# Two transpose and product steps of a batch's ending moved one step earlier in an attention kernel

### What does this kernel compute?

```python
q, k, v = heads(hs @ Wq.T + bq), heads(hs @ Wk.T + bk), heads(hs @ Wv.T + bv)
scores = einsum('bhqd,bhkd->bhqk', q, k) * SCALE
esc = einsum('bhqd,bhkd->bhqk', eq, ek) / sqrt(HD) * exp(-DECAY * |i - j|)
attn = softmax(scores + ENT * esc)
ctx = einsum('bhqk,bhkd->bhqd', attn, mixed)        # mixed: values turned by amplitude and phase
x1 = layernorm(hs + ctx @ Wo.T + bo) * ln_g + ln_b
x = layernorm(hs + x1)
x_q = fp8(bf16(x) / s_in); k_q = fp8(kernel / s_k)  # the ending's last part: quantize,
y = bf16((x_q @ k_q) * (s_in * s_k)) + bias         # product, scale, bias
out = layernorm(x + y)
```

### What was edited?

TensorE's transposes of the quantized rows go from step (13, 1) to (13, 0), and its FFN products from (13, 3) to (13, 2). ScalarE's copy goes from (13, 2) to (13, 1), and its scaled copy from (14, 0) to (13, 3). VectorE's program is as it was.

```diff
-        NORMED_AT, OUTPUT_AT, QUANTIZED_AT, FFN_AT = (3, 2), (5, 3), (13, 1), (13, 3)
+        NORMED_AT, OUTPUT_AT, QUANTIZED_AT, FFN_AT = (3, 2), (5, 3), (13, 0), (13, 2)
...
-                if (slot, j) == (13, 2):
+                if (slot, j) == (13, 1):
                     hold(act, c_pe, PE_C * b + 3)
                     nc.scalar.activation(xqT[:, :], MBh[:, 0:S], ACT.Copy).then_inc(c_act, 1)
-                if (slot, j) == (14, 0):
+                if (slot, j) == (13, 3):
                     hold(act, c_pe, PE_C * b + PE_C)
                     hold(act, c_act, ACT_C * b + 4)
                     product = MB[:, :].rearrange("p (t n) -> p t n", t=NT)
```

### What does the profiler show before the change?

How to read it: one execution, slowest core, us unless ns; L and a number is a source line. 1 busy time by engine, 2 the same in 40 slices (tenths; PEclk the granted TensorE clock), 3 DMA queues, 4 the chain that set the end, 5 groups by cost and what they waited for, 6 DMA issues and landing times. The chain is left out here.

```text
span 392.8 us, 6469 instructions
## 1 busy us (share of the span) xinstructions
PE 310.3 (79%) x2055; PEld 154.9 (39%) x2055; DVE 306.9 (78%) x868; ACT 194.0 (49%) x346; POOL 201.4 (51%) x265
## 2 busy tenths in 40 slices
PE   3827467398998999999878889989897989979701
PEld 1515223153543444454333434544353544334300
DVE  3997798178877777799795978899998879985385
ACT  1334300255665666665544655546554645468521
POOL 1368795373856666448464773263434423633042
PEclk9978656579999999999988999999999999999965
DMA  7268857875857657483935847556773820000000
GB/s 248 56 240 142 144 140 151 220 140 95 148 95 158 117 137 140 115 143 78 156 82 90 172 98 172 93 86 109 120 129 72 141 36 0 4 3 3 27 0 27
DMA packets 31524, 42.50 MB, mean 108 GB/s; under 512 B 6649, under 2 KB 24697, under 8 KB 31481
## 3 DMA queue, kind: packets, MB, share of 16 engines
q1 hardware_dynamic: 29538, 41.69, 52.2%
q10 hardware_dynamic: 1952, 0.40, 0.5%
HBM read 31.10 MB, written 10.49 MB: 106 GB/s over the span
## 5 line engine op out<-in xcount | busy, mean ns | idle before, releaser
L1200 DVE CUSTOM_DVE_ANT_0 sheet<-SB,sheet 128x512 f32<-128x512 f32 x256 | 169.0, 687 | 46.1 <-PE SB L490 27.1
L754 ACT ACTIVATE PT<-ST 128x512 f32<-128x512 f32 x248 | 141.6, 599 | 116.5 <-PE ST L531 80.3
L917 POOL TENSOR_TENSOR Rm<-sheet,mx 128x512 f32<-128x512 f32 x64 | 67.4, 1054 | 87.1 <-DVE mx L1200 57.1
L526 PE MATMUL ST<-id_sb,Rm 128*128 128x128 f32 x248 | 77.0, 310 | 21.8 <-ACT PT L754 13.5
L490 PE MATMUL SB<-Kst,Qst 96*128 96x256 bf16 (+1 forms) x192 | 64.2, 334 | 11.7 <-DVE mx L1200 11.7
L542 PE MATMUL CB<-PT,Vst 128*32 128x512 f32 x512 | 69.2, 613 | 0.4 <-ACT PT L754 0.4
L492 PE MATMUL SB<-Kst,Qst 96*128 96x256 bf16 (+1 forms) x192 | 63.2, 329 | 0.0
L526 PEld LDWEIGHTS ST<-id_sb,Rm 128*128 128x128 f32 x248 | 35.3, 142 | 54.0 <-ACT PT L754 35.8
L528 PE MATMUL ST<-Qst,Kst 99*128 99x384 bf16 (+2 forms) x186 | 52.1, 280 | 0.0
L531 PE MATMUL ST<-Qst,Kst 99*128 99x128 bf16 (+2 forms) x186 | 51.3, 276 | 0.0
L1190 DVE TENSOR_TENSOR sheet<-EB,fix_sb 128x512 f32<-128x512 f32 x64 | 44.1, 689 | 7.9 <-PE EB L475 2.4
(11 more groups left out here) (210 smaller groups left out, 384.0 us busy)
## 6 DMA issues: line engine op xcount, KB each, us to landing
stacks<-parts SPq DMA_DIRECT2D x16, 384.0 KB, 9.1
Kst<-stacks SPq DMA_DIRECT2D x32, 192.0 KB
Qst<-stacks SPq DMA_DIRECT2D x32, 192.0 KB
Kst<-stacks SPq DMA_DIRECT2D x32, 128.0 KB
Qst<-stacks SPq DMA_DIRECT2D x32, 128.0 KB
Kst<-stacks SPq DMA_DIRECT2D x32, 64.0 KB
Qst<-stacks SPq DMA_DIRECT2D x32, 64.0 KB
stacks<-Rm SPq DMA_DIRECT2D x4, 384.0 KB, 3.6
```

The lines of the kernel that those rows point to most:

```text
L526: s = mm(bank[:, tile], Rm[:, rm_slot(b, c, j), t, :], id_sb[:, :], start=True, stop=True, is_transpose=True)
L754: nc.scalar.activation(PT[:, t % 2, j, :], turned_bank(b, c, 4 * t + j)[:, :], ACT.Exp).then_inc(exp_ready, 1)
L917: nc.gpsimd.tensor_tensor(Rm[:, rm_slot(b, c, j), :, :], scored_diag[j % 2], m, ALU.subtract).then_inc(rm_ready, 1)
L1200: v.tensor_tensor_reduce(out=scored(j % 2, t), in0=score_bank(4 * j + t)[:, :], in1=window(t), scale=1.0, scalar=NEG, op0=ALU.add, op1=ALU ...
```

### What were the times without the change?

| what | value |
|---|---|
| time, median of 3 | 394.65 us (394.48 to 396.75) |
| profiled execution: its own time | 394.65 us |
| profiled execution: span | 392.8 us |
| TensorE matmul busy | 310.3 us (79%) |
| VectorE busy | 306.9 us (78%) |
| ScalarE busy | 194.0 us (49%) |
| GpSimd busy | 201.4 us (51%) |
| mean granted clock of TensorE | 0.914 |
| L1200 on VectorE, 256 times | 169.0 us, mean 687 ns |

### What did the forecast say?

The change was taken to act only in slot 13, through hand-overs between TensorE and VectorE. Terms of +1.0, -0.5 and 0 us for the second, first and third endings gave +0.5 on 394.65: 395.2 us, range 393.8 to 397.0.

### What happened to the run time?

Run time went up by 0.85%.

The kernel takes 399.31 us (median of 10, 397.16 to 402.26) against 397.0 us for the kernel before in the same comparison (median of 10, 394.48 to 397.79). The ratio is 1.0085, with a 95% interval of 1.0054 to 1.0114: slower by 3.4 us, 2.1 to 4.5. It is the ratio of the means, 399.88 us over 32 executions of the changed kernel (those ten among them) and 396.51 us over ten of the kernel before; the two medians differ by 2.3 us. The ten executions of each kernel spread over 3.3 us (before) and 5.1 us (after).

A forecast was written before the change was run, and what follows sets the result against it.

The forecast's parts named there:

- The first ending: Slot 13, first ending: later scores' cost met by the projection no longer held 1.5 us by the scaled copy; net -0.5 us.
- The 1.0 us that it set against the gain: First ending, slot 13: the same cost as in the second ending, from scores made later, about 1.0 us.
- The second ending: Slot 13, second ending: scores behind TensorE's wait and FFN products ahead of scores make VectorE about 1.0 us later.
- The term: Second ending, slot 13: 0.68 us of scores plus 0.39 us of FFN products, less 0.03 slack, about 1.0 us.
- The third ending: Third ending, with no scores of a next batch left: the move costs nothing and gains nothing, 0 us.
- VectorE's 3.7 us wait for the scaled copy: Taken to be in the third ending only, where VectorE is not what the end waits for: worth nothing.
- The way to slower that was named: Both endings: late scores starve VectorE, later hand-overs move along, 2 x 1.4 us or more, lower clock: 398.8 us; chance 0.05.

### Why was the prediction wrong?

Slots are measured here between the starts of VectorE's first operation in each (the diagonal fix, L1190), and the tail from the last of these to the end; it holds the third ending. The last part of a batch's ending (quantizing, transposes, FFN products, bias, norm) is threaded through the last slots of the next batch.

The prediction was +0.5 us, to 395.2 us with a range up to 397.0. Measured were 399.31 us and a ratio of 1.0085, +3.4 us. The level of the kernel before was itself higher in the comparison, 397.0 us instead of 394.65 us, which no argument on the change could cover; but the direction and size of the difference are the prediction's to explain.

**The main cause**, the largest single piece in the profiles. In the first of the three endings VectorE's bias and sum (L1284, L1285) now meet two long GpSimd operations (L907, L892) and wait for them: 4.57 us for the two instead of 1.11. The slot in which they stand takes 8.95 us instead of 7.97. With the two GpSimd operations cut from 512 to 16 columns the same slot of the changed kernel takes 5.48 us, and L1284 and L1285 take 1.11 us again. So the change had won about 2.5 us there (an estimate, 7.97 less 5.48) and lost 3.5 by the overlap. With the same cut in the kernel before, the slot did not get shorter (8.48 us, at a granted clock of 0.80 against 0.98). The overlap came with the products and the scaled copy a step early alone, was absent with the transposes alone early and with the scaled copy put back, and came again, within 0.01 us, in a second profile of the change. The Trainium skill, "SBUF — State Buffer", section "Who interferes with whom", says that a VectorE instruction with two inputs in SBUF contends with a GpSimd instruction that reads SBUF. In its section "Summary: rules for kernel authors" the same page of the Trainium skill says that the second of them to issue blocks until the first has finished. The trace agrees in the order: L1284 ended at 216.25 us, 0.28 after L907 at 215.97, and L1285 0.54 us after L892. Both are less than the 0.42 and 0.69 us that they take alone; why is not shown. The maxima L1200, with one of its two inputs in PSUM, kept its 0.69 us during L907.

**The first ending: -0.5 us forecast.** This is the step that failed. The prediction took the whole 1.5 us that the projection had waited for the scaled copy off the path, and asked only what else TensorE might wait for. It did not ask what VectorE, let go earlier, would run into: 3.46 us of blocking by GpSimd. (It also has the scaled copy two steps earlier; the change moves it by one.) The 1.0 us that it set against the gain, for the later scores, was 0.46 at full clock (slot 13 takes 3.44 us in the unchanged order and 3.90 in the changed one). Slot 14 cost +0.98, and the three slots behind it +0.32. Together this is +1.8 us where -0.5 was forecast.

The +0.32 is the least certain piece. In both profiles of the changed kernel TensorE waited 2.32 us for VectorE at the end of the overlap, and the granted clock was 0.90 in the three slots, against 1.00 before. In the profile with the products alone early it was 0.74 there, and in the five without the overlap 1.00. But at 1.00 the four edited kernels without the overlap took 13.34 to 14.07 us for these slots, and the changed kernel's 13.57 lies among them. The first of the three slots takes 4.93 to 4.95 us in all eight profiles, at clocks from 0.50 to 1.00; the difference is in the other two. So neither the overlap nor the clock in these slots is shown to be its cause, nor was it tried whether the wait lowers the clock.

**The second ending: +1.0 us forecast**, as a step's scores and the FFN products pass around a wait. Right in mechanism, too large in size. TensorE does wait for the last quantizing operation with a step's scores unmade, 2.20 us instead of 1.01, and VectorE does come late, but by 0.43 (slot 13 takes 3.47 us before and 3.90 after). The term was built from durations (0.68 and 0.39 us). What the later work feels is the pitch from the start of one group of matmuls to the start of the next, 0.49 and 0.23 us, as a group's end overlaps with the next. Of this 0.72 us, 0.29 went into time that TensorE had idled behind the transposes before. With the products alone early, slot 13 grew by 0.22, their pitch.

**The third ending: no cost forecast.** Wrong by 0.49 us. That VectorE's 3.7 us wait for the scaled copy was worth nothing held (3.15 us after, and no gain). But the copy, 0.69 us on ScalarE, went ahead of an exponential instead of behind it, and in the tail TensorE waits for the exponentials. The tail took 47.92 us before, 48.41 after, 48.45 with the products alone early, and 47.99 with the transposes alone early. With the scaled copy alone put back it took 48.12, so its place accounts for some 0.3 us of the 0.49; the rest is not explained.

**The sum.** The pieces are 0.46 + 0.98 + 0.32 + 0.43 + 0.49 = 2.7 us, or 0.68% of 397.0, inside the measured interval (0.54% to 1.14%). All but the third compare stages whose granted clocks agree within 0.02. Whether the rest up to 0.85% is scatter or more half-clock time after the change stays open. This account rests on the stages of single profiles, and the timed totals do not follow the overlap. The products alone early, with the overlap, timed at 0.9995 (0.9949 to 1.0041) of the kernel before, and the transposes alone early, without it, at 0.9992 (0.9934 to 1.0050). With the two GpSimd operations cut the changed kernel timed at 1.0018 (0.9977 to 1.0059), below the change's 1.0085, as the account has it. But the change with the scaled copy put back timed at 1.0096 (1.0060 to 1.0132), no better than the change, though its overlap was gone: in its profile the projection's wait was back (1.71 us), and the clock was low in that slot (0.64). What makes its timed total that long stays open.

**The way to slower that was named** (late scores starve VectorE in both endings, 398.8 us) came near in time but not in cause: the late scores cost 0.43 and 0.46 us in the two endings, where 1.4 or more each was named.

### What carries over to other kernels?

Before a wait is counted as won, follow the engine that it lets go and look at what its next instructions will run beside: here an element-wise VectorE operation with two SBUF inputs went from a gap between two GpSimd operations into the middle of them and took four times as long. On an engine that others wait for at each step, moving an off-path operation ahead of an on-path one costs time even where the wait it ends is worthless: here 0.3 to 0.5 us for a copy of 0.69. Price moved matmuls by the pitch between their starts. Where totals scatter by 1%, compare stages between fixed marks at the same granted clock.

### What did the runs show of the hardware?

A VectorE operation of 0.42 us (bf16) or 0.69 us (fp32), both inputs in SBUF, took 1.85 and 2.72 us when it began 0.57 and 0.17 us after a GpSimd operation of 2.14 and 2.35 us; the GpSimd operations did not get longer (2.13 and 2.45 us before). Where GpSimd began first, VectorE bore the whole cost. In the kernel before, the fp32 operation began first, 0.46 us ahead of the second GpSimd operation: it kept its 0.69 us, and the GpSimd one took 2.45 us, where GpSimd's same operation beside VectorE's maxima alone took 2.36 and 2.37.

The granted clock fell to half of 2.4 GHz for some time in slots 13 to 15 of an ending in all eight profiles, but not always in the same slot. The second ending's slot 13 takes 3.47 us (before) or 3.90 (changed) at full clock. At granted clocks of 0.50 to 0.68 it took 5.2 to 6.3 us in three profiles with the transposes early, and 4.60 at 0.65 in one with them in their old place.
